# Dense experts on one chip: Sinkhorn iterations in a rhythm of seven steps, and expert outputs with tokens on partitions

## What was changed

The iterations no longer stand in steps 0 to 18. Step 0 has one, and then steps 2 to 5, 8 to 12, 15 to 19 and 22 to 25 have one each; the absorptions stand in steps 7, 14, 21 and 27. The matmul that sums an iteration's column over partitions stands two or three steps later in PE's order, behind the gate, the up or the down product. The gate products have two banks of their own and the up products three, each with its own semaphore, so that the SiLU waits for the gate product alone. The down product takes the hidden tile as the stationary side, 128 tokens at a time, so that its result has the tokens on partitions; it needs no transposes. Expert outputs are copied to SBUF, and all mixings stand behind the products of steps 30 and 31, the last straight from its bank. The choice of two experts moves from steps 20 to 22 to steps 27 to 29.

```diff
-MIX_STEP = 23
-FIRST_STEP, PACE = 0, (1, 1)
+PERIOD = 7
+TOTALED_AT = ((2, "gate"), (2, "up"), (2, "up"), (2, "down"), (3, "gate"))
...
+        self.step_of, self.total_at, self.absorb_at, self.log_at = [], {}, {}, {}
+        for span, n in enumerate(self.SPANS):
+            for k in range(n):
+                self.step_of.append(span * PERIOD + 1 + k if self.step_of else 0)
+                later, behind = TOTALED_AT[k]
+                self.total_at.setdefault((self.step_of[-1] + later, behind), []).append(len(self.step_of) - 1)
+            self.absorb_at[self.step_of[-1] + 2] = span
+            self.log_at[(span + 1) * PERIOD - (span == len(self.SPANS) - 1)] = span
...
-    STEPS, RING, LAG, PAIRS_UP, Y = E0 * FC, 4, 3, 3, 6
+    STEPS, SILUS, PRODUCTS, LAG, TAKE_LATER = E0 * FC, 3, 5, 4, 8
+    GATE, UP, Y, TURN = (0, 1), (2, 3, 4), (5, 6), 0
+    MIX_STEP = 27
+    MIXED_AT = {MIX_STEP + 3: (0, 1), MIX_STEP + 4: tuple(range(2, E0 - 1))}
...
-                nc.tensor.matmul(bank[Y][:, :], down[:, e, c, :], product[n % RING][:, :], start=(c == 0), stop=(c == FC - 1)).then_inc(S["narrowed"], 1)
...
                 for t in range(TT):
-                    last = nc.tensor.transpose(bank[TURN][:, t * P:(t + 1) * P], yT[:, e, t * P:(t + 1) * P], p.ident[:, :])
-                last.then_inc(S["y_turned"], 1)
+                    of_tile = slice(t * P, (t + 1) * P)
+                    last = nc.tensor.matmul(o[:, of_tile], product[n % PRODUCTS][:, of_tile], down[:, e, c, :], start=(c == 0 and t == 0),
+                                            stop=(c == FC - 1 and t == TT - 1))
+                last.then_inc(S["narrowed"], 1)
...
             for n in range(STEPS):
-                widen(n)
...
-                for i in hooks.get(n - 1, ()):
-                    plan.pe_total(pe, plan.GUARDED + i)
+                if plan and n == 2:
+                    p.keep_running(bank[Y[0]], 16)
+                    for i in range(plan.GUARDED):
+                        plan.pe_total(pe, i)
+                    p.keep_running(bank[Y[0]], 14)
+                gate(n)
+                totals(n, "gate")
+                up(n)
+                totals(n, "up")
                 if n >= LAG:
                     narrow(n - LAG)
-                for e in mix_at.get(n, ()):
-                    turn(e)
+                totals(n, "down")
...
             for n in range(STEPS):
-                for i in hooks.get(n, ()):
-                    plan.dve_sums(chain, i)
-                for i in mix_at.get(n - 1, ()):
-                    mix(i)
+                if n in sums_at:
+                    plan.dve_sums(chain, sums_at[n])
+                if n in absorb_at:
+                    plan.dve_absorb(chain, absorb_at[n])
                 dve.wait_ge(S["silued"], n + 1)
...
+                for i in MIXED_AT.get(n, ()):
+                    dve.wait_ge(S["y_taken"], i + 1)
+                    mix(i, y[:, i])
+            dve.wait_ge(S["narrowed"], STEPS)
+            mix(E0 - 1, bank[Y[(E0 - 1) % len(Y)]][:, :].rearrange("p (t d) -> p t d", t=TT))
```

More of the change, by code:

```diff
@@ L802, in gated_experts @@
     sb = lambda k, shape, dt=F32: p.sb(f"{name}_{k}", shape, dt, ctx=ctx)
-    STEPS, RING, LAG, PAIRS_UP, Y = E0 * FC, 4, 3, 3, 6
-    silu, product = [sb(f"silu{i}", [P, T]) for i in range(2)], [sb(f"product{i}", [P, T]) for i in range(RING)]
-    yT, xn = p.Z[:].rearrange("p n d -> p (n d)").rearrange("p (e t) -> p e t", e=E0), p.x4
+    STEPS, SILUS, PRODUCTS, LAG, TAKE_LATER = E0 * FC, 3, 5, 4, 8
+    GATE, UP, Y, TURN = (0, 1), (2, 3, 4), (5, 6), 0
+    silu, product = [sb(f"silu{i}", [P, T]) for i in range(SILUS)], [sb(f"product{i}", [P, T]) for i in range(PRODUCTS)]
+    y, xn = p.Z[:].rearrange("p (e t) d -> p e t d", e=E0), p.x4
     la, e = sb("la", [P, TT, E0]), sb("e", [P, TT, E0])
@@ L810, in gated_experts @@
     parts = {"high": p.w1_high, "low": p.w1_low}
-    gate, up = ({k: w[:, :, i, :] for k, w in parts.items()} for i in range(2))
+    of_gate, of_up = ({k: w[:, :, i, :] for k, w in parts.items()} for i in range(2))
     down = p.w1_raw[:, :, 2, :].rearrange("p e (c d) -> p e c d", c=FC)
-    S = {k: p.sem(f"{name}_{k}") for k in ("upped", "silued", "multiplied", "narrowed", "y_taken", "y_turned", "dve", "act",
+    S = {k: p.sem(f"{name}_{k}") for k in ("gated", "upped", "silued", "multiplied", "narrowed", "y_taken", "dve", "act",
                                         "var", "guess", "normed", "x_turned", "x_high", "framed", "mixed")}
[L815 to L823, removed]
+    sums_at = {n: i for i, n in enumerate(plan.step_of)} if plan else {}
+    absorb_at, log_at, total_at = (plan.absorb_at, plan.log_at, plan.total_at) if plan else ({}, {}, {})
+    MIX_STEP = 27
+    MIXED_AT = {MIX_STEP + 3: (0, 1), MIX_STEP + 4: tuple(range(2, E0 - 1))}
     with nc.Block() as block:
@@ L833, in _, with three @@
         def _(pe):
[L834 to L845, removed]
+            def three(o, matrix, n):
+                e, c = n // FC, n % FC
+                for i, (of_weight, of_token) in enumerate(SPLIT):
+                    last = nc.tensor.matmul(o[:, :], matrix[of_weight][:, e, c * P:(c + 1) * P], p.XT_parts[of_token][:, :],
+                                            start=(i == 0), stop=(i == len(SPLIT) - 1))
+                return last
@@ new lines, in gate, with up @@
+            def gate(n):
+                if plan and n % FC == 0:
+                    pe.wait_ge(p.w1_split, n // FC * 2 + 1)
+                if n >= len(GATE):
+                    pe.wait_ge(S["silued"], n - len(GATE) + 1)
+                three(bank[GATE[n % len(GATE)]], of_gate, n).then_inc(S["gated"], 1)
+            def up(n):
+                if plan and n % FC == 0:
+                    pe.wait_ge(p.w1_split, n // FC * 2 + 2)
+                if n >= len(UP):
+                    pe.wait_ge(S["multiplied"], n - len(UP) + 1)
+                three(bank[UP[n % len(UP)]], of_up, n).then_inc(S["upped"], 1)
@@ L847, in narrow @@
             def narrow(n):
                 e, c = n // FC, n % FC
+                o = bank[Y[e % len(Y)]]
                 pe.wait_ge(S["multiplied"], n + 1)
-                if c == 0 and e:
-                    pe.wait_ge(S["y_taken"], e)
-                nc.tensor.matmul(bank[Y][:, :], down[:, e, c, :], product[n % RING][:, :], start=(c == 0), stop=(c == FC - 1)).then_inc(S["narrowed"], 1)
[L855 to L861, removed]
-                for t in range(TT):
-                    last = nc.tensor.transpose(bank[TURN][:, t * P:(t + 1) * P], yT[:, e, t * P:(t + 1) * P], p.ident[:, :])
-                last.then_inc(S["y_turned"], 1)
@@ L866, in _ @@
-            for n in range(STEPS):
-                widen(n)
[L868 to L872, removed]
-                for i in hooks.get(n - 1, ()):
-                    plan.pe_total(pe, plan.GUARDED + i)
+                if c == 0 and e >= len(Y):
+                    pe.wait_ge(S["y_taken"], e - len(Y) + 1)
@@ new lines, in narrow, with totals @@
+                for t in range(TT):
+                    of_tile = slice(t * P, (t + 1) * P)
+                    last = nc.tensor.matmul(o[:, of_tile], product[n % PRODUCTS][:, of_tile], down[:, e, c, :], start=(c == 0 and t == 0),
+                                            stop=(c == FC - 1 and t == TT - 1))
+                last.then_inc(S["narrowed"], 1)
+            def totals(n, behind):
+                for i in total_at.get((n, behind), ()):
+                    plan.pe_total(pe, plan.GUARDED + i)
@@ L879, in _ @@
-            for i in hooks.get(STEPS - 1, ()):
-                plan.pe_total(pe, plan.GUARDED + i)
+                totals(n, "down")
             for n in range(STEPS - LAG, STEPS):
                 narrow(n)
-            for e in sum((es for n, es in mix_at.items() if n >= STEPS), []):
-                turn(e)
-            p.keep_running(bank[0], 20)
+            p.keep_running(bank[1], 20)
             pe.wait_ge(S["normed"], 1)
             for t in range(TT):
-                last = nc.tensor.transpose(bank[Y][:, t * P:(t + 1) * P], xn[:, t, :], p.ident[:, :])
+                last = nc.tensor.transpose(bank[TURN][:, t * P:(t + 1) * P], xn[:, t, :], p.ident[:, :])
@@ L899, in take @@
                 act.wait_ge(S["narrowed"], (e + 1) * FC)
-                a(yT[:, e, :], bank[Y][:, :], ACT.Copy).then_inc(S["y_taken"], 1)
+                a(y[:, e], bank[Y[e % len(Y)]][:, :].rearrange("p (t d) -> p t d", t=TT), ACT.Copy).then_inc(S["y_taken"], 1)
             for n in range(STEPS):
[L903 to L908, removed]
-                for i in hooks.get(n, ()):
[L910 to L914, removed]
+                act.wait_ge(S["gated"], n + 1)
+                if n >= SILUS:
+                    act.wait_ge(S["multiplied"], n - SILUS + 1)
+                a(silu[n % SILUS][:, :], bank[GATE[n % len(GATE)]][:, :], ACT.Silu).then_inc(S["silued"], 1)
+                if n >= TAKE_LATER and n % FC == 0:
```

(42 more changed lines are left out.)

## What the kernel has to compute

```python
def _sinkhorn(cost, n_iters=20, epsilon=0.05):
    la = cost / epsilon
    for _ in range(n_iters):
        la = la - logsumexp(la, axis=-1, keepdims=True)
        la = la - logsumexp(la, axis=-2, keepdims=True)
    return jnp.exp(la)

xf = x.reshape(B * T, D)                       # D = 128
pi = _sinkhorn(-(xf @ gate_W.T))               # E = 8
_, top_idx = jax.lax.top_k(pi, 2)
g = jnp.einsum('nd,efd->enf', xf, W_gate)      # F = 512
u = jnp.einsum('nd,efd->enf', xf, W_up)
y = jnp.einsum('enf,edf->end', jax.nn.silu(g) * u, W_down)
for k in range(2):
    out = out + y[top_idx[:, k], n_ar] * pi[:, k:k + 1]
```

## Baseline

| what | value |
|---|---|
| time, median of three | 331.24 us |
| profiled execution, its own time | 327.67 us |
| its span on the slowest core, core 0 | 325.7 us |
| spans of all cores | 319.3 to 325.7 us |
| PE busy, share of the span | 274.4 us, 84% |
| DVE busy | 221.3 us, 68% |
| ACT busy | 120.5 us, 37% |
| first and last start of the 32 products on DVE (line 967) | 105.0 and 198.1 us |
| transposes of expert outputs on PE (line 863), 32 of them | 4.9 us busy |
| mixings on DVE (line 954), 32 instructions | 9.0 us busy |

### Its profile

One profiled execution on the slowest core, in us unless ns is written; L12 is line 12 of the kernel. 1 busy time (PEld: TensorE's weight loads), 2 busy tenths in 40 slices (PEclk: granted clock), 3 DMA queues, 4 the chain that ended last, 5 costly groups with the idle time before them and its releaser, 6 DMA issues. The chain is left out here.

```text
span 325.7 us, 4440 instructions; the slowest of 8 cores (319.3 to 325.7 us)
## 1 busy us (share of the span) xinstructions
PE 274.4 (84%) x1488; PEld 180.4 (55%) x1488; DVE 221.3 (68%) x619; ACT 120.5 (37%) x224; POOL 75.3 (23%) x96
## 2 busy tenths in 40 slices
PE   8969989999968497888799999787987998979760
PEld 3535978987744354454456764353645645445350
DVE  3886552999975988989868654593996664006571
ACT  2671154545314124344463224211104466733410
POOL 3450061636500840000000000038443310110211
PEclk9999987999979779999999999899999999999995
DMA  6888899000000000000000000017867300000001
GB/s 181 224 246 196 183 318 336 28 1 2 0 1 2 0 0 1 0 2 0 0 0 1 0 2 1 0 31 165 193 149 160 85 4 0 2 3 0 0 2 39
DMA packets 15692, 20.83 MB, mean 64 GB/s; under 512 B 3600, under 2 KB 9888, under 8 KB 15664
## 3 DMA queue, kind: packets, MB, share of 16 engines
q1 hardware_dynamic: 14880, 19.37, 22.5%
q10 hardware_dynamic: 784, 1.11, 1.6%
HBM read 13.86 MB, written 0.26 MB: 43 GB/s over the span
## 5 line engine op out<-in xcount | busy, mean ns | idle before, releaser
L90 PE MATMUL bank<-ballast 128*128 128x512 bf16 x215 | 53.0, 395 | 4.8 <-DVE own_la_latent_peak L1371 1.8
L843 PE MATMUL bank<-XT_high,own_w_high 128*128 128x512 f32 x64 | 36.4, 568 | 3.2 <-PEq L161 3.2
L90 PEld LDWEIGHTS bank<-ballast 128*128 128x128 bf16 x215 | 21.2, 103 | 28.7 <-issue 8.6
L906 ACT ACTIVATE own_ffn_silu<-bank 128x512 f32<-128x512 f32 x32 | 18.7, 597 | 46.5 <-PE bank L843 46.4
L853 PE MATMUL bank<-own_ffn_product,own_w_raw 128*128 128x512 f32 x64 | 34.7, 630 | 0.2 <-ACT Z L900 0.2
L1371 DVE TENSOR_REDUCE own_la_latent_peak<-bank 128x1 f32<-128x512 f32 (+3 forms) x44 | 26.8, 638 | 11.4 <-PE bank L1216 11.1
L967 DVE TENSOR_TENSOR own_ffn_product<-own_ffn_silu,bank 128x512 f32<-128x512 f32 x32 | 21.7, 682 | 11.4 <-DVE XB L954 5.7
L1330 ACT ACTIVATE own_la_prob<-bank 128x512 f32<-128x512 f32 (+1 forms) x44 | 23.0, 559 | 16.5 <-PE bank L1240 11.0
L843 PE MATMUL bank<-XT_low,own_w_high 128*128 128x512 f32 x64 | 26.1, 409 | 0.0
L843 PE MATMUL bank<-XT_high,own_w_low 128*128 128x512 f32 x64 | 26.0, 406 | 0.0
L1132 POOL TENSOR_TENSOR own_la_parts<-own_la_kr,own_la_parts 128x512 fp32r<-128x512 f32 x2 | 2.6, 1281 | 100.4 <-ACT own_la_parts L1343 100.4
(11 more groups left out here) (323 smaller groups left out, 572.6 us busy)
## 6 DMA issues: line engine op xcount, KB each, us to landing
own_w_raw<-in_ffn_w SPq DMA_DIRECT2D x8, 768.0 KB, 14.1
own_la_stack<-own_la_parts SPq DMA_DIRECT2D x20, 128.0 KB, 2.6
own_la_stack<-Z SPq DMA_DIRECT2D x20, 128.0 KB, 2.5
X<-in_x SPq DMA_DIRECT2D x8, 256.0 KB, 7.0
w_wk<-in_wk SPq DMA_DIRECT2D x1, 512.0 KB, 6.5
w_wqT<-in_wqT SPq DMA_DIRECT2D x1, 512.0 KB, 6.2
w_wv<-in_wv SPq DMA_DIRECT2D x1, 512.0 KB, 6.7
w_wo<-in_wo SPq DMA_DIRECT2D x1, 512.0 KB, 6.6
```

The costliest lines, as they stand in the source:

```text
L90: self.nc.tensor.matmul(bank[:, :], self.ballast[:, 0:P], self.ballast[:, :], start=True, stop=True)
L843: last = nc.tensor.matmul(o[:, :], matrix[of_weight][:, e, c * P:(c + 1) * P], p.XT_parts[of_token][:, :], start=(i == 0), stop=(i == len( ...
L906: a(silu[n % 2][:, :], bank[n % PAIRS_UP * 2][:, :], ACT.Silu).then_inc(S["silued"], 1)
```

## Expected

Bound: DVE's 76 us, with PE owing about as much; 5 us of waits put the last product at 186, not 198.1. Mixing ends 10.4 us earlier, less 1 for the clock: 321.5 us, range 316.5 to 328.

## On the chip

The kernel now needs 4.4% less time.

The changed kernel takes 316.99 us (median of four runs, 315.17 to 318.08) against 332.31 us for the kernel before (four runs, 329.23 to 337.29). The ratio is 0.9563, with a 95% interval of 0.9466 to 0.966: 14.5 us less, 11.3 to 17.7 by the interval. The two profiled executions took 327.67 and 316.26 us, 11.4 less. The forecast was 321.5 us, with a range from 316.5 to 328.

A forecast was written before the change was run, and what follows sets the result against it.

The forecast's parts named there:

- Two engines limit the loop in turns, and spreading lets them fill each other's gaps: Expert loop: DVE nearly full during Sinkhorn iterations, PE afterwards; 19 iterations over steps 0 to 25 hide behind 2.25 us PE steps.
- PE may run two to three steps ahead: Expert loop: the change lets PE lead by two to three steps, hiding iterations behind its 2.25 us steps.
- DVE's work in the loop, 76 us: Loop on DVE: products 19, iterations 43.5, GpSimd's slowing 4, absorptions 3.6, choice of two 3.7, two mixings 2.3 us.
- the share of GpSimd, put at 4 us: Start of the loop: GpSimd slows DVE, adding about 4 us to its work.
- The waits of the two engines on one another, sized at 5 us: Expert loop: an estimated allowance of 5 us for PE and DVE waiting on one another.
- The down product as eight short matmuls, about 1 us more on PE in all: Down products on PE: 0.89 us to the next product's start against 0.86, about 1 us in all.
- The mixings behind the loop, 1.7 us more: Behind the last product: six mixings of 1.13 us, so mixing ends at 193.5 us instead of 203.9.
- A lower clock after PE's longer pause ahead of the next stage, 1 us: After PE's longer pause: a lower clock gives back 1 us of the 10.4 us gained.
- What follows is otherwise unchanged: Everything after the mixings, apart from the 1 us for the clock, was taken to stay unchanged.
- The rival: PE's order: totals behind whole gate or up products cost DVE 19 us, time about 335 us; no separate chance given.

## Looking back

### Why the prediction was right in direction and too small in size

The main cause: the expert loop, from the first to the last of its 32 products on DVE, fell from 93.1 to 77.1 us, and 12.3 of these 16.0 us come from the schedule: Sinkhorn iterations spread among steps without one, and their totals (the small matmul on PE that sums an iteration over partitions) two to three steps later in PE's order. With both put back as the kernel before had them, but all else changed, the loop took 89.4 us. With only the iterations spread it took 87.6, with only the totals late 94.1, with both 77.1. What fell is DVE's waiting: its idle gaps in the loop were 13.1 us before, 13.6 with the old schedule put back, and are 2.0 now. The rest of the change brought the other 3.7 us: four mixings, 4.5 us of DVE's work, were moved out of the loop, and 2.2 us of them come back behind it.

The measured 316.99 us lie near the low end of the forecast range, which began at 316.5.

- **Two engines limit the loop in turns, and spreading lets them fill each other's gaps: right.** Before, PE stood 13.6 us at the totals on core 0 while iterations ran, and DVE was busy 7.4 and then 5.9 of 10 us once they were over. Now PE is busy 9.5 to 10.0 and DVE 8.9 to 9.4 of 10 us in every stretch from 125 to 175 us.
- **PE may run two to three steps ahead, and this makes it work: borne out, but its share is not separated.** With each total placed one step behind its iteration PE could not run ahead; ACT's logarithms then came behind a late gate product, DVE stood about 3.2 us at each of four absorptions, and the loop grew by 10.5 us. Part of that may be the place of the logarithms, which stayed where the late totals want them: with early totals, packed iterations and logarithms right behind the last iteration's step DVE waited under 0.2 us for them. The Trainium skill, "TensorE: Matmul & The Clock Gate", section "Step-by-step: what each phase is for", says that matmuls stay in program order and only weight loads are pulled ahead. The waits agree: with iterations packed and totals late PE stood 3.58 us at one total, and the gate product behind it began only then.
- **DVE's work in the loop, 76 us: right within 1 us.** It measured 75.1 us. The difference is mostly the share of GpSimd, put at 4 us: iterations and this share together took 46.3 us and not 47.5. While GpSimd is busy at the start of the loop (7.9 of 10 us from 105 to 115 us on core 0), a 128x256 multiplication of DVE takes up to 1.25 us instead of 0.42.
- **The waits of the two engines on one another, sized at 5 us: this is the term that failed.** DVE's were 2.0 us in the mean of the cores, all at three or four totals. The loop was forecast at 81 us and took 77.1. A reading that fits the waits: the lead of two to three steps takes up the unevenness, and nearly all totals stand ready when DVE needs them. The forecast gave no row for the 5 us.
- **The down product as eight short matmuls, about 1 us more on PE in all: right within 2 us.** A down product in the new form takes 0.89 us to the start of what follows where a total stands next to it and 0.81 elsewhere (139.04 to 139.85 us on core 7), against 0.86 before, so over 32 of them at most 1 us more and rather a little less. The same section of the Trainium skill says that the next tile's weights load while the current matmul runs. This trace agrees: the eight weight loads, 0.19 us each, cost nothing that shows. Putting 3.5 us of transposes on PE back cost 1.4 us of loop.
- **The mixings behind the loop, 1.7 us more: nearly right.** They cost 2.2 more. A tile takes 0.26 us to the start of the next of the same expert, read from SBUF or from the bank; between experts it is 0.45 us, as each waits for the one before.
- **A lower clock after PE's longer pause ahead of the next stage, 1 us: about right.** Against the kernel before, the normalisation took 0.4 us more and the next stage up to its first score product 0.3 more. Keeping PE busy through the pause with 39 instead of 20 idle matmuls gave back 0.4 and 0.8 us, more than was lost, as the kernel before had a low clock there too (0.69 from 210 to 215 us on core 0).
- **What follows is otherwise unchanged: off by 1.5 us.** 0.8 us more stand in pieces that jump by 1.6 us on single cores in either kernel, and 0.7 us behind the program's last down product, where the code did not change. It was 11.7 us before and 12.4 in the changed kernel and in each of its variants that was measured there. Its cause is open.
- **The rival, each total standing later makes DVE wait 1 us more, 19 us in all and a time of 335 us: it did not happen here.** DVE waited 2.0 us for totals in all. With the iterations packed and the totals late it waited 6.0 us for about four totals, up to 2.7 us for one, and 10.0 us ahead of products once the iterations were over; the time was 331.88 us, 1.0247 of the kernel before.

In sum the forecast took 12.1 us off the loop and gave back 1.7 for the mixings and 1 for the clock, 9.4 us in all; the forecast time, 321.5 us, is 9.7 us below the 331.24 us it started from. The mean span showed 16.0 off the loop, 2.2 back for the mixings and 2.2 for all that follows, 11.6 us in all. Of the 3.9 us by which the loop was overestimated, 3.0 stand in the term for waits and 0.9 in DVE's work; the 1.5 us of what follows and 0.5 of the mixings went the other way. The timed gain, 14.5 us with an interval from 11.3 to 17.7, holds the 11.6 us of the spans and not the forecast gain. What makes the timed gain 2.9 us larger than that of the spans is not shown.

### What to carry to other kernels

Where two engines share a loop and each has its slack in another half of it, spread the second workload among the steps, and check at the same time how far the in-order engine may run ahead: here the spread alone brought 1.8 us, the later totals alone lost 4.7, both brought 12.3. Add up each engine's work over the whole loop: in this case, with a lead of two to three steps between them, the loop took little more than DVE's own work, 77.1 against 75.1 us. Undo such a change in all four corners before crediting one part of it, and see that each corner has its other instructions well placed: here two totals collided in one corner and logarithms stood late in another. Split the loop of one engine into its own work and its gaps, before and after: here DVE's gaps, 13.1 and then 2.0 us, tell where 11.1 of the 16.0 us came from.

### What the runs showed that was not expected

- A wait of one small matmul can cost twice: with the iterations packed and the totals late PE stood 3.58 us at a total, and then ran at a granted clock of 0.50, starts of 512-column matmuls 0.43 us apart instead of 0.23. The Trainium skill, "TensorE: Matmul & The Clock Gate", section "What's actually happening", says that "the default state is throttled, and activity releases the throttle". The traces agree: in the changed kernel the granted clock was 0.50 from 189 to 194 us, behind PE's pause ahead of the next stage, and 0.85 there when idle matmuls filled the pause.
- Eight weight loads and eight matmuls of 128 columns per down product kept PE busy no longer than the two long ones before, 33.7 us busy against 34.7, although the weight loads rose from 11.0 to 32.3 us busy.
- The mixing gained nothing from reading SBUF instead of PSUM: 0.26 us from one 128 x 128 tile to the next in either case.
- A stretch of unchanged code differs by 1.6 us between cores and executions (44.3 or 45.9 us from the first to the last score product on nearly every core, 47.6 once), which is as much as several effects studied here; the means of eight cores and the cut of the trace into parts tell them apart where the total does not.
